# The rotary sine term taken from the other half of each head across partitions, in place of projections with swapped weights

## The diff under test

Before, the sine term came from a second projection of queries and of keys, with weights whose two halves of each head were exchanged. After, each projection is made once. The projection's columns are ordered anew, so that the first halves of all heads are on partitions 0 to 63 and the second halves on 64 to 127. VectorE makes the sine product in two instructions of 64 partitions, each of which reads one half of the partitions and writes the other. With that order, a stacked row no longer comes from a single run of 128 partitions: each of the four copies per batch becomes four copies of 32 partitions, one for each side of the stack and each half of the head. The loads of the weights lose the two swapped matrices.

```diff
@@ -186,7 +186,8 @@
 HALF = 64
 PLAIN_ROWS = 60
 SHIFTED_ROWS = 62
-STACK_DMAS = SPLIT * 16
+QUARTER = 32
+STACK_DMAS = SPLIT * 4 * 16
 MAXROW_DMAS = 2 * 16
 
 
@@ -367,8 +368,12 @@
                         sp.wait_ge(S.lo[0], n(b))
                     if r == 2:
                         sp.wait_ge(S.lo[1], n(b))
-                    sp.dma_start(words(T.stack[buf][r::ROW, :]), words(parts[b % 2][:, q:k + 1:k - q, :]))\
-                        .then_inc(S.stack[buf], 16)
+                    for side in range(2):
+                        for half in range(2):
+                            to, at = half * HALF + side * QUARTER + r, side * HALF + half * QUARTER
+                            sp.dma_start(words(T.stack[buf][to:to + QUARTER - r:ROW, :]),
+                                         words(parts[b % 2][at:at + QUARTER, q:k + 1:k - q, :]))\
+                                .then_inc(S.stack[buf], 16)
 
             def spare_rows(dst, region):
                 at = region * REGION
@@ -642,8 +647,11 @@
                 dve.wait_ge(S.turn[kind], n(b))
                 dve.wait_ge(S.rot[which], n(b - 1))
                 dve.tensor_tensor(t_cos[:, which, :], misc[kind][:, 0:SEQ], T.cos[:, :], ALU.mult)
-                dve.tensor_tensor(t_sin[:, which, :], misc[kind][:, SEQ:2 * SEQ], T.sin[:, :], ALU.mult)\
-                    .then_inc(S.taken[kind], 1)
+                for low in (0, HALF):
+                    high = HALF - low
+                    ins = dve.tensor_tensor(t_sin[low:low + HALF, which, :], misc[kind][high:high + HALF, 0:SEQ],
+                                            T.sin[high:high + HALF, :], ALU.mult)
+                ins.then_inc(S.taken[kind], 1)
 
             def norm_heads(b):
                 heads = misc["head_t"][:, :].rearrange("p (a c) -> p a c", c=VW)
@@ -767,18 +775,14 @@
                         ins = pe.matmul(bank[:, k * LAT:(k + 1) * LAT], unT[:, k * P:(k + 1) * P], T.wdkv[:, :],
                                         start=True, stop=True)
                 elif kind == "q":
-                    for half, w in enumerate((T.wq, T.wq_swap)):
-                        ins = pe.matmul(bank[:, half * SEQ:(half + 1) * SEQ], w[:, :], unT[:, :],
-                                        start=True, stop=True)
+                    ins = pe.matmul(bank[:, 0:SEQ], T.wq[:, :], unT[:, :], start=True, stop=True)
                 elif kind == "latent_t":
                     pe.wait_ge(S.latn, n(b))
                     for k in range(KT):
                         ins = pe.transpose(bank[0:LAT, k * P:(k + 1) * P], latn[:, k, :], T.ident[:, :])
                 elif kind == "k":
                     pe.wait_ge(S.taken["latent_t"], n(b))
-                    for half, w in enumerate((T.wuk, T.wuk_swap)):
-                        ins = pe.matmul(bank[:, half * SEQ:(half + 1) * SEQ], w[:, :], latT[:, b % 2, :],
-                                        start=True, stop=True)
+                    ins = pe.matmul(bank[:, 0:SEQ], T.wuk[:, :], latT[:, b % 2, :], start=True, stop=True)
                 elif kind == "v":
                     for k in range(KT):
                         ins = pe.matmul(bank[:, k * D:(k + 1) * D], latT[:, b % 2, k * P:(k + 1) * P], T.wuv[:, :],
@@ -1594,19 +1598,14 @@
     inv_freq = (np.float32(1.0) / np.float32(10000.0) ** (np.arange(half, dtype=np.float32) / np.float32(half)))
     angle = np.arange(SEQ, dtype=np.float32)[:, None] * inv_freq[None, :].astype(np.float32)
     cos, sin = np.cos(angle).T, np.sin(angle).T
-    cos8 = np.concatenate([cos, cos])
-    sin8 = np.concatenate([-sin, sin])
-    rows = lambda a: np.ascontiguousarray(np.tile(np.repeat(a, HH, axis=0), (2, 1)), dtype=np.float32)
-    return rows(cos8), rows(sin8)
-
-
-def by_dim(w, swap=False):
-
-    w = w.reshape(MH, MD, w.shape[1])
-    if swap:
-        w = np.concatenate([w[:, MD // 2:], w[:, :MD // 2]], axis=1)
-    w = w.reshape(2, HH, MD, w.shape[2])
-    return np.ascontiguousarray(w.transpose(3, 0, 2, 1).reshape(w.shape[3], MH * MD))
+    rows = lambda a: np.ascontiguousarray(np.repeat(np.tile(a, (2, 1)), HH, axis=0), dtype=np.float32)
+    return np.concatenate([rows(cos), rows(cos)]), np.concatenate([rows(sin), rows(-sin)])
+
+
+def by_dim(w):
+
+    w = w.reshape(2, HH, 2, MD // 2, w.shape[1])
+    return np.ascontiguousarray(w.transpose(4, 2, 0, 3, 1).reshape(w.shape[4], MH * MD))
 
 
 def by_pair(w):
@@ -1621,8 +1620,8 @@
     col = lambda a: np.ascontiguousarray(a.reshape(-1, 1))
     a = {
         "x": v["L0_attn_x"],
-        "wq": by_dim(v["L0_ffn_Wq"]), "wq_swap": by_dim(v["L0_ffn_Wq"], True),
-        "wuk": by_dim(v["L0_ffn_Wuk"]), "wuk_swap": by_dim(v["L0_ffn_Wuk"], True),
+        "wq": by_dim(v["L0_ffn_Wq"]),
+        "wuk": by_dim(v["L0_ffn_Wuk"]),
         "wuv": np.ascontiguousarray(by_pair(v["L0_ffn_Wuv"]).T), "wo": np.ascontiguousarray(by_pair(v["L0_ffn_Wo"].T)),
         "wdkv": np.ascontiguousarray(v["L0_ffn_Wdkv"].T), "cos": cos, "sin": sin,
         "norm2": col(v["L0_ffn_norm2_w"]), "gate": np.ascontiguousarray(v["L0_ffn_gate_w"].T),
```

More of the change, by code:

```diff
@@ L59, in words @@
     return view.bitcast(F32)
-LATENT_WEIGHTS = {"wdkv": LAT, "wq": P, "wq_swap": P, "wo": D, "cos": SEQ, "sin": SEQ, "norm1": 1}
-LATENT_ROWS = {"wuk": P, "wuk_swap": P, "wuv": D, "ln_g": 1, "ln_b": 1}
+LATENT_WEIGHTS = {"wdkv": LAT, "wq": P, "wo": D, "cos": SEQ, "sin": SEQ, "norm1": 1}
+LATENT_ROWS = {"wuk": P, "wuv": D, "ln_g": 1, "ln_b": 1}
 WEIGHTS = {"norm2": 1, "gate": NE, "awq": AH * AD, "awk": P, "awv": AD, "awo": PAIRS * D, "norm_w": 1, "norm_b": 1}
@@ L1674, in build @@
         T.spread, sw = packed("spread", P, SPREAD)
-        T.wdkv, T.wq, T.wq_swap, T.wo = lw["wdkv"], lw["wq"], lw["wq_swap"], lw["wo"]
+        T.wdkv, T.wq, T.wo = lw["wdkv"], lw["wq"], lw["wo"]
         T.cos, T.sin, T.norm1 = lw["cos"], lw["sin"], lw["norm1"]
-        T.wuk, T.wuk_swap, T.wuv, T.ln_g, T.ln_b = lr["wuk"], lr["wuk_swap"], lr["wuv"], lr["ln_g"], lr["ln_b"]
+        T.wuk, T.wuv, T.ln_g, T.ln_b = lr["wuk"], lr["wuv"], lr["ln_g"], lr["ln_b"]
         T.norm2, T.gate, T.gate_b = w["norm2"], w["gate"], sw["gate_b"]
```

## The computation

```python
def apply_rope(x):                       # x: (b, heads, t, 8)
    half = d // 2
    ang = pos * inv_freq[None, :]
    sin, cos = jnp.sin(ang), jnp.cos(ang)
    x1, x2 = x[..., :half], x[..., half:]
    return jnp.concatenate([x1 * cos - x2 * sin, x1 * sin + x2 * cos], axis=-1)

def mla_attention(x, Wq, Wdkv, Wuk, Wuv, Wo, ln_g, ln_b):
    q = heads(x @ Wq.T)                  # 16 heads of 8
    latent = layernorm(x @ Wdkv.T, ln_g, ln_b)
    k, v = heads(latent @ Wuk.T), heads(latent @ Wuv.T)
    q, k = apply_rope(q), apply_rope(k)
    scores = jnp.einsum('bhqd,bhkd->bhqk', q, k) / np.sqrt(8)
    attn = jax.nn.softmax(jnp.where(causal, scores, -jnp.inf), axis=-1)
    return merge(jnp.einsum('bhqk,bhkd->bhqd', attn, v)) @ Wo.T

# reference
x = x + 0.5 * ffn(_layernorm(x))         # mla_attention, then the experts
x = x + attn(_layernorm(x))              # multi-query attention
x = x + 0.5 * ffn(_layernorm(x))
```

## The kernel as it stood

| what | before |
|---|---|
| median of three runs | 1199.68 us (1197.82 to 1200.86) |
| the profiled execution, and its span | 1196.12 us, 1194.4 us |
| PE, DVE, ACT, POOL busy over the span | 1031.3, 791.4, 682.5, 635.9 us |
| copies from `parts` to `stack` | 128 of 256 KB, 4.5 us to landing (median) |
| SyncE's first copy of each iteration, `mt_hi` | starts at 185.16, 201.74, 218.33 us |
| first copy into `stack`, first score product from it | start at 22.9 us, 32.7 us |
| TensorE waits for VectorE's maxima, 100 to 300 us | 4.5 us in 17 times |
| VectorE waits for `mt_hi` and for score banks, 100 to 300 us | 13.6 us in 13 times, 10.6 us in 27 times |

### Profiler output for the unedited kernel

How to read it: one execution, slowest core, us unless ns; L and a number is a source line. 1 busy time by engine, 2 the same in 40 slices (tenths; PEclk the granted TensorE clock), 3 DMA queues, 4 the chain that set the end, 5 groups by cost and what they waited for, 6 DMA issues and landing times. The chain is left out here.

```text
span 1194.4 us, 27712 instructions
## 1 busy us (share of the span) xinstructions
PE 1031.3 (86%) x9096; PEld 726.5 (61%) x9096; DVE 791.4 (66%) x2316; ACT 682.5 (57%) x1893; POOL 635.9 (53%) x1205
## 2 busy tenths in 40 slices
PE   3899999999639956999999998489999999863994
PEld 2566767766427744677777776246767676542773
DVE  4578888887224425888888886367888888721442
ACT  4167776776502214888888887116777767640221
POOL 6378988886513551122222212537888888650454
PEclk9999999999659987999999999559999999965997
DMA  5334553332144622000000000132334433204461
GB/s 151 86 102 104 155 155 92 76 86 67 41 193 141 226 80 71 2 1 1 0 0 0 0 2 1 36 72 54 71 88 102 101 82 80 71 33 190 165 223 45
DMA packets 52328, 97.02 MB, mean 81 GB/s; under 512 B 5680, under 2 KB 35832, under 8 KB 52208
## 3 DMA queue, kind: packets, MB, share of 16 engines
q1 hardware_dynamic: 45296, 77.27, 23.2%
q0 software_dynamic: 6912, 18.24, 4.1%
HBM read 36.23 MB, written 25.03 MB: 51 GB/s over the span
## 5 line engine op out<-in xcount | busy, mean ns | idle before, releaser
L664 DVE TENSOR_REDUCE mla_mx<-mla_mxp 128x2 f32<-128x512 f32 (+1 forms) x384 | 246.5, 683 | 51.4 <-PE mla_mxp L867 47.6
L505 ACT ACTIVATE mla_pr<-mla_st 128x512 f32<-128x512 f32 x384 | 208.2, 594 | 120.7 <-PE mla_st L843 120.1
L434 POOL TENSOR_SCALAR_AFFINE_SELECT mla_pr<-mla_pr 128x256 f32<-128x256 f32 (+1 forms) x384 | 179.4, 484 | 62.0 <-ACT mla_pr L505 55.9
L855 PE MATMUL mla_mxp<-neg,ident_bf 128*128 128x256 bf16 (+1 forms) x384 | 105.2, 326 | 16.6 <-DVE mla_mx L664 15.8
L1335 ACT ACTIVATE mqa_pr<-mqa_s,mqa_nmax 128x256 f32<-128x256 f32 x256 | 118.1, 483 | 0.6
L867 PE MATMUL mla_mxp<-stack 60*128 60x256 f32 (+1 forms) x1024 | 112.1, 320 | 0.0
L889 PE MATMUL mla_ov<-mla_pr,va 128*32 128x256 f32 (+1 forms) x2048 | 103.2, 345 | 6.2 <-POOL mla_pr L434 6.1
L867 PEld LDWEIGHTS mla_mxp<-stack 60*128 60x128 f32 x1024 | 75.5, 195 | 48.3 <-issue 38.7
L1084 DVE TENSOR_SCALAR moe_h<-moe_hp,moe_w 128x512 f32<-128x512 f32 x44 | 32.9, 748 | 107.5 <-PE moe_hp L1127 107.5
L1136 PEld LDWEIGHTS moe_yp<-moe_w,moe_h 128*128 128x128 f32 x704 | 88.1, 194 | 22.2 <-issue 22.2
L1342 ACT ACTIVATE mqa_pt<-mqa_ptp 128x512 f32<-128x512 f32 x128 | 78.0, 610 | 36.8 <-PE mqa_ptp L1522 35.7
(11 more groups left out here) (183 smaller groups left out, 2210.2 us busy)
## 6 DMA issues: line engine op xcount, KB each, us to landing
stack<-mla_parts SPq DMA_DIRECT2D x128, 256.0 KB, 4.5
moe_rows<-sorted_rows SPq DMA_DIRECT2D x22, 784.0 KB, 4.5
moe_w<-in_experts SPq DMA_DIRECT2D x22, 578.0 KB, 5.8
sorted_rows<-spare SPq DMA_DIRECT2D x8, 784.0 KB, 4.1
X<-middle SPq DMA_DIRECT2D x3, 512.0 KB, 6.3
sorted_rows<-mla_rows,mla_pos POOLq DMA_INDIRECT x64, 2.7
middle<-moe_o,moe_rows POOLq DMA_INDIRECT x44, 3.2
out<-moe_o,moe_rows POOLq DMA_INDIRECT x44, 2.9
```

The source lines that it names most:

```text
L434: ins = pool.affine_select(out=view, in_=view, compare_op=ALU.is_ge, fill=0.0, base=0, pattern=[[0, heads], [1, P]], channel_multiplier=-1)
L505: act.activation(pr[:, 2 * v + half, :], st[half][:, :], ACT.Exp, scale=MSCALE)\
L664: dve.tensor_reduce(mx[b % 2][:, t, half * HH + h:half * HH + h + heads], heads_of(mxp[half], v), AX.X, ALU.max, negate=True).then_inc(S.m ...
L855: pe.matmul(heads_of(mxp[half], v)[:, :, t * P:(t + 1) * P], T.ident_bf[:, :], T.neg[:, 0:heads, :], start=True, stop=False, skip_group_ch ...
```

## Measured

Slower: a run takes 9.3% more time than it did.

The kernel after takes 1311.03 us (median of four runs, 1299.84 to 1316.12) against 1200.27 us before: ratio 1.0928, interval 1.0865 to 1.0992. It is 9% slower. The profiled execution took 1299.84 us, its span is 1298.1 us (1194.4 before).

A forecast was written before the change was run, and what follows sets the result against it. VectorE was to bound latent-attention iterations at about 15.9 us instead of 16.6: 0.6 us gained in each of about 30, 18 us, less 12 us of fill, net 6 us faster: 1194 us, range 1180 to 1212.

The forecast's parts named there:

- VectorE's cycle: Latent-attention phases: VectorE's busy 14.0 us per iteration rises to 14.9; with part of its 1.0 us waits, about 15.9 us.
- The sine product would only grow by the second instruction: VectorE, latent-attention phases: two instructions of an assumed 0.415 us each, adding 0.83 us per iteration.
- TensorE would give back 1.0 us per iteration: Latent-attention phases: half the query and key products go, about 1.0 us per iteration, at most 32 us; TensorE's floor 15.6 us.
- The copies' cycle: Stack copies, latent-attention phases: 9.1 us of issues, 3.4 landing, 3.1 TensorE: 15.7 us, or 16.9 with slower issues and landing.
- The fill of each phase: Start of each latent-attention phase: TensorE waits for the first stack; twelve additional issues cost some 6 us, 12 in all.
- The strongest way to a slower time: Stack copies hold iterations at 16.9 us, 0.3 over today's: about 1221 us at worst, 1208 if half comes; slower 0.30.
- the 22 us added there: Slower case of the stack copies: 10 us from longer iterations plus 12 us for filling the phases.

## Looking back

### Why the prediction was wrong

The forecast was 1194 us (1180 to 1212); the kernel took 1311.03 us, ratio 1.0928 (1.0865 to 1.0992). The direction and the size were wrong.

**Main cause.** Splitting the sine product into two VectorE instructions makes VectorE late at one handover in every iteration; TensorE stands still there, and after such a stand, though not after each, its clock falls to 1.2 GHz for some 10 us. With this split alone put into the kernel before, without any crossing of partitions, it took 1258.55 us (ratio 1.0483), 60 of the 111 us. Sixteen copies in place of four alone are worth 25 us, and the removed projections, a small gain by themselves, lengthen the waits beside the other two. That the standing lowers the clock was shown by giving TensorE more to do: two unused products per batch in the place of the wait brought the kernel after from 1311.03 to 1254.95 us and the granted clock from 0.859 to 0.907; one such product beside the split alone brought 1258.55 to 1233.97 us. By the lengths of the iterations in the profiled executions, an estimate, about 71 us of the 106 lost are low clock, 35 are the longer iteration at full clock (17.8 us in place of 16.6). The Trainium skill, "TensorE: Matmul & The Clock Gate", section "What's actually happening", says that the array's clock is gated by how busy TensorE was recently; the two runs with added products agree with that.

Step by step:

- **VectorE's cycle was put at 15.9 us, from its busy time of 14.0 us, 0.83 us of new work and its waits.** This is the step that failed worst. Full-clock iterations took 17.8 us with the split alone. With one unused product beside the split, where the clock stayed up from 147 to 290 us, VectorE was busy 15.6 us per iteration, 1.6 more than before in place of 0.83. Its waits for the copy of the maxima stayed near 0.9 us. Its other waits, for score banks above all, and the short gaps between its instructions, which the sum put at nothing, were 1.6 us before and 1.3 us then. The average over the iteration also hid how little slack VectorE had at one handover: before, its one-hot rows were ready at 191.5 us and TensorE's product that needs them began at 192.1 us, 0.7 us later. After, counted from the start of the sine product, the rows are ready 0.99 us later (0.45 the second instruction, 0.44 an instruction that was held up, 0.1 lost overlap), and TensorE's value products in front of it end 0.47 us sooner. That makes a wait of 0.94 us for the one-hot rows, and 0.6 us for the maxima right behind it.
- **The sine product would only grow by the second instruction, 0.415 us.** The instruction itself measured 422 ns, so this term was right. Missing was an instruction behind it: an operation on eight columns went from 168 to 608 ns (median), as it now began during GpSimd's rotary sum and ended with it. With the sine product in one instruction again it took 166 ns. The Trainium skill, "SBUF — State Buffer", section "SBUF: two separate sides", says that VectorE, with two SBUF inputs, and GpSimd lock a shared pair of ports for a whole instruction. The trace agrees for this pair. It does not for every GpSimd instruction: before, the same instruction ran wholly inside GpSimd's two-column power of 0.73 us and took its 0.17 us.
- **TensorE would give back 1.0 us per iteration.** With the projections left out and nothing else changed it was busy 15.6 us per iteration in place of 16.3, so its work shrank by 0.75 us. But the kernel took 1198.34 us (ratio 0.9966): 16.3 us per iteration in place of 16.6, the rest turned into waits for VectorE, and two iterations inside the phases fell to the low clock. Beside the other parts the removal was a loss: with TensorE's work put back into the kernel after it took 1287.11 us, 24 us less.
- **The copies' cycle (sixteen issues, landing, and TensorE's reads up to the next) was put at 15.7 us, 16.9 at worst.** With sixteen copies in the kernel before it took 1224.81 us (ratio 1.0208). Sixteen issues took 10.96 to 11.39 us, 0.7 each and not 0.6. Where TensorE waited for the last, it went on 3.4 to 4.1 us after that issue, near the 3.4 assumed. The cycle that this gives, 15 x 0.7 + 3.6 + 3.1 = 17.2 us, is what the iterations that waited for copies then took (17.1 to 17.4 us from 123 to 192 us; 16.6 to 17.8 over both phases). The mechanism was right and the issue time mis-sized. (The sum itself had slips that change nothing: 15 issues of 0.6 us are 9.0 and not 9.1 us, the total 15.5, and 17.0 at worst.)
- **The fill of each phase would cost 6 us.** It cost about half. From the first copy into the stack to the first copy of the maxima 29.8 us passed before, in both phases, and 32.7 and 32.5 us after; with the sixteen copies alone it was 31.8 and 31.6 us. TensorE did stand 5.2 us for the first stack, where it had not waited before, and its first score product from it started at 36.0 us instead of 32.7.
- **The strongest way to a slower time was seen in the copies (1208 to 1221 us).** With only the four copies of before in the kernel after it still took 1280.23 us. (Half of the 22 us added there would have been 1211 us, not 1208.) The danger lay in VectorE, and TensorE's clock, 1.00 in all of the steady stretch before, stood in no term of the sum.

The parts don't add up one by one: 25 us for the copies, 60 for the split and a gain of 4 us for the removed work make about 81, and the whole is 111. The removed work is what changes sign: it lengthens the waits for an engine that is already late (the one for the one-hot rows was 0.94 us, and 0.5 us with the work put back). With the sine product in one instruction again, sixteen copies and the removed work took 1252.62 us, against 1224.81 us for the copies alone.

What stays open: how much of the pace of 17.8 us would go if the held eight-column instruction (`mla_order`) ran beside no large GpSimd instruction. With the one-hot rows made first it left the rotary sum, but fell beside GpSimd's masking of the attention weights and took 0.51 us. Open is also which waits lower the clock. With the sine product in one instruction again TensorE stood about 1.5 us per iteration too, in two places some 7 us apart, and its clock stayed 1.00 from 128.6 to 268.5 us.

### What to carry to other kernels

Before work is moved from the busiest engine to one that is busy 85% of the time, follow the timeline of the receiving engine from handover to handover, and count what its new timing will collide with, instead of its average per iteration. Here a wait of 1.5 us on TensorE, which was busy nearly all the time before, cost 2 to 5 us more in the iterations where its clock fell, and removing its work cost time where the work removed became a wait. When the granted clock drops between two versions, fill the suspected wait with unused products: if the kernel gets faster, as here by 56 us, the wait costs more than its own time, by the clock.

### What the runs showed of the hardware

- Waits of 1.5 us in all, close together, were followed by some 10 us at half clock (1.2 GHz from 200.6 to about 211 us in the kernel after), in which the value products took 2.57 in place of 1.51 us. With the one-hot rows first, the iteration after such waits (1.16 and 0.31 us at 200 us) kept the upper clock and took 17.7 us, so it does not follow each time. With the sine product in one instruction again, waits of 1.14 us and, 7 us later, 0.47 us in all left the clock at 1.00 from 128.6 to 268.5 us.
- An eight-column VectorE instruction took 0.61 us beside a 0.72 us GpSimd sum of 128x256 that had begun 0.14 us before it, 0.51 us beside GpSimd's masking of the attention weights, and 0.17 us inside a 0.73 us GpSimd power on two columns.
- Two VectorE instructions of 64 partitions take twice the time of one of 128: 422 ns each (median) against 415. Where they read the same partitions as they wrote, it was 417 ns, so reading the other half of the partitions cost some 5 ns.
- A copy of 64 KB over 32 partitions took SyncE 0.64 us to issue (median) and 0.7 us from one to the next; one of 256 KB over 128 partitions took 0.61 and 0.65 us. A quarter of the bytes saved nothing of the issue.
